# A transformer kernel on one core: five PSUM banks in one pool, and no filler matmuls on the identity

## The edit

Five banks (`turn`, `linear`, `hidden0`, `hidden1`, `probs`) become one pool `shared` of five, from which every PE step but `scores` and `values` takes the bank that comes first in the list of free ones. `scores` and `output` stay as they are. The filler step is gone, from the planner and from the PE's program. All priority tables have new numbers, and four estimated durations of the planner are new (`qk_sum` 1.3 to 1.45, `qk_root` 3.5 to 3.3, `qk_scale` 1.0 to 0.75, `qk_low` 1.75 to 1.9). So the order of the steps on each engine is another one. What each real step computes, and the instructions that it consists of, stay the same.

```
-GROUP_US = [-6.5, -554.0]
-ATT_BASE = [-3890.5, -875.0, -147.0, -2073.0, 1326.5, -859.0, 551.0, 1266.0]
-MLP_BASE = [374.5, 2507.0, -998.5, -79.5, -1090.5, -2655.5, 3581.0, -1914.5]
+GROUP_US = [81.0, -773.5]
+ATT_BASE = [-3878.0, -405.0, -957.5, -1640.5, 2687.5, -1074.0, -179.5, -267.0]
+MLP_BASE = [350.5, 2374.0, -1996.5, 607.5, -1990.0, -3083.5, 3844.0, -2502.5]
...
-BANK_KINDS = {"turn": ["turn"], "linear": ["linear"], "hidden": ["hidden0", "hidden1"],
-              "scores": ["scores"], "probs": ["probs"], "output": ["output"]}
+BANK_KINDS = {"shared": ["shared0", "shared1", "shared2", "shared3", "shared4"], "scores": ["scores"],
+              "output": ["output"]}
 BANKS = [b for kind in BANK_KINDS.values() for b in kind]
+KIND_OF = {b: kind for kind, banks in BANK_KINDS.items() for b in banks}
...
             add(("norm_turn", kind, n), "PE", 0.29, [("norm_apply", kind, n), prev(("norm_turn", kind), n)]
-                + [("modulated", c) for c in mods], "turn", at=a)
+                + [("modulated", c) for c in mods], "shared", at=a)
...
-            else:
-                if e == "PE" and len(orders["PE"]) - warmed < n_pe and any(free.values()):
...
-                        b = min((b for bs in free.values() for b in bs), key=lambda b: freed_at[b])
-                        orders["PE"].append(("warm", b, used[b]))
-                        busy["PE"], warmed = ("warm",), warmed + 1
...
-                free[b.rstrip("01")].append(b)
-                freed_at[b] = now
+                free[KIND_OF[b]].append(b)
...
-            def warm(b, t):
-
-                pe.wait_ge(consts_set, 1)
-                if t >= 1:
-                    pe.wait_ge(freed[b], t)
-                dst = ps_scores[0] if b == "scores" else psum[b]
-                pe.matmul(dst[:, 0:P], ident[:, :], ident[:, :], start=True, stop=True)
```

More of the change, by code:

```diff
@@ L89 @@
-MLP_SPAN = [-1198.5, 1936.5]
+    'Wfc1': 3607.0, 'Wg': 8987.0, 'Wkv': 3867.5, 'Wq': 9734.5, 'Wqkv': 2701.0, 'Wu': -1136.5, 'ada': 2871.0,
+    'tw1': 321.0, 'tw2': -1923.0}
+MLP_SPAN = [-2036.0, 2370.0]
 SHIFT = {
[L91 to L106, removed]
[3 rows of a table removed]
@@ new lines @@
+    'warm': 900.0, 'angles': -619.0, 'attn_copy': -47.0, 'cond_silu': 2919.5, 'cond_tanh': -646.0, 'down':
+    798.5, 'exp': 2722.5, 'fc1': -2274.5, 'gamma_load': -4731.5, 'gamma_store': 1399.0, 'gate': 664.0,
+    'gate_up': 2436.0, 'gelu': -3079.0, 'gelu_in': 2731.5, 'gelu_inner': 2741.5, 'head_clip': -802.5,
+    'head_exp': 1077.0, 'inv_copy': 1461.0, 'inv_spread': 170.0, 'inv_turn': -436.0, 'k_copy': 852.5,
+    'k_turn': -141.5, 'load': -1617.0, 'load_small': -1274.0, 'load_whole': 2005.0, 'load_x': -2368.5,
@@ new lines @@
+    'mask_add': -1578.0, 'modulate': 4533.5, 'modulated': -3842.5, 'norm_apply': -5802.0, 'norm_high':
+    -953.0, 'norm_low': 2059.5, 'norm_mod': 2024.0, 'norm_probs': -1088.5, 'norm_root': 7769.5,
+    'norm_stats': -4963.0, 'norm_turn': 99.5, 'probs_copy': -2482.0, 'probs_turn': -1207.0, 'project':
+    1091.0, 'q_copy': -2268.5, 'q_turn': 2105.5, 'qk1_copy': 3741.0, 'qk1_turn': -5696.0, 'qk_copy':
+    -1100.5, 'qk_high': -2675.5, 'qk_low': -1418.0, 'qk_product': -5816.0, 'qk_root': 3376.5, 'qk_scale':
@@ new lines @@
+    -1240.0, 'qk_square': -5146.0, 'qk_sum': 2837.5, 'qkv1_copy': -2793.0, 'qkv1_product': 3165.0,
+    'residual': -2405.0, 'residual_add': 1497.0, 'rope': 1727.0, 'row_inverse': 3051.5, 'row_max': -2497.5,
+    'scores': -1151.5, 'sines': 3874.0, 'store': 7205.5, 'sum_inverse': -3335.5, 'tanh': 2494.0, 'v_copy':
+    -5208.0, 'v_product': 858.5, 'values': 64.0, 'weight_high': 1055.0, 'weight_low': 234.5, ('norm_stats',
+    'a'): 555.0, ('norm_stats', 'm'): -1194.0, ('norm_root', 'a'): -1150.0, ('norm_root', 'm'): -1521.5,
@@ L243, in list_steps @@
                 w_ready = ("weight_low", CHUNK_AT[("Wqkv", 2)])
-                add(("qk_product", n), "PE", 1.55, [("norm_low", "a", n), w_ready, last_j.get(("qk", j))], "linear", at=a)
+                add(("qk_product", n), "PE", 1.55, [("norm_low", "a", n), w_ready, last_j.get(("qk", j))], "shared", at=a)
                 add(("qk_copy", n), "DVE", 0.6, [("qk_product", n), ("load_small",), last_j.get(("qk", j))], frees=("qk_product", n),
@@ L315, in list_steps @@
             add(("project", n), "PE", 0.95, [("attn_copy", n), ("load_whole", "Wproj" if layer == 0 else "Wo"), prev(("project",), n)]
-                + ([("gamma_load", pair)] if layer == 0 else []), "linear", at=g)
+                + ([("gamma_load", pair)] if layer == 0 else []), "shared", at=g)
             add(("residual", "a", n), "DVE", 0.335, [("project", n), prev(("residual", "a"), n)]
@@ L334, in list_steps @@
             w_ready = LAST_CHUNK["Wfc1"] if layer == 0 else CHUNK_AT[("Wu", 2 * (c // 2))]
-            add(key, "PE", 1.51, [("norm_low", "m", 2 * r + 1), ("weight_low", w_ready)] + o[-1:], "hidden", at=a)
+            add(key, "PE", 1.51, [("norm_low", "m", 2 * r + 1), ("weight_low", w_ready)] + o[-1:], "shared", at=a)
             if layer == 0:
@@ L348, in list_steps @@
             add(("down", n), "PE", 3.45, [done, ("load_whole", "Wfc2" if layer == 0 else "Wd"),
-                                        prev(("down",), n)], "linear", at=a)
+                                        prev(("down",), n)], "shared", at=a)
             add(("residual", "m", n), "DVE", 0.335, [("down", n), prev(("residual", "m"), n)]
@@ L468, in make_orders @@
         now, what, k = events.pop(0)
-        if what == 2:
-            busy["PE"] = None
-        elif what == 0:
+        if what == 0:
             busy[steps[k][0]] = None
@@ L1574, in down @@
                 ins.then_inc(full, 1)
[L1576 removed]
+            steps = {"modulate": modulate,
                      "norm_turn": norm_turn, "qk_product": qk_product, "v_product": v_product,
```

38 lines of the change are left out of this document (13 added, 25 removed), and 6 rows, old and new, of the table SHIFT.

## The program it belongs to

```
# layer 0: 16 heads of 16, cosine attention, gelu MLP of width 1024
ada = silu(cond) @ Wada.T + bada            # gamma1, gamma2, scale1, scale2, shift1, shift2
x = x + attn0(ln(x) * (scale1 + 1) + shift1) * gamma1
x = x + (gelu((ln(x) * (scale2 + 1) + shift2) @ Wfc1.T + bfc1) @ Wfc2.T + bfc2) * gamma2
# layer 1: 8 query heads of 32, one key/value head, rotary positions, gated MLP of width 1024
x = x + attn1(rms(x) * w1 * (1 + cond @ tw1.T)) @ Wo.T
h = rms(x) * w2 * (1 + cond @ tw2.T)
x = x + (silu(h @ Wg.T) * (h @ Wu.T)) @ Wd.T
```

## Where the time went without the edit

| | |
|---|---|
| median of 3 runs | 325.62 us (325.44 to 325.73) |
| the profiled execution, own time | 326.22 us |
| its span, first to last instruction | 324.3 us |
| mean granted TensorE clock in it | 0.968 |
| busy in the span | PE 297.7 us (92%), DVE 221.0 (68%), ACT 205.8 (63%), POOL 155.5 (48%) |
| filler matmuls (line 1406) | 202, 35.5 us of PE busy time |

### Its profile

How to read it: one execution, slowest core, us unless ns; L and a number is a source line. 1 busy time by engine, 2 the same in 40 slices (tenths; PEclk the granted TensorE clock), 3 DMA queues, 4 the chain that set the end, 5 groups by cost and what they waited for, 6 DMA issues and landing times.

```text
span 324.3 us, 7219 instructions
## 1 busy us (share of the span) xinstructions
PE 297.7 (92%) x2458; PEld 250.5 (77%) x2458; DVE 221.0 (68%) x535; ACT 205.8 (63%) x698; POOL 155.5 (48%) x289
## 2 busy tenths in 40 slices
PE   6999789899879889977998999999999999999986
PEld 6979567668757667756787787889878988898975
DVE  4864996799885797799768567774748863661431
ACT  3553799999987797885899845448654535531210
POOL 3728885778947725895423453642246231320000
PEclk9596987999999999999999999999999999999999
DMA  6997622020000100000000100000000000000000
GB/s 184 250 299 246 217 83 80 32 68 3 0 2 0 68 0 3 3 1 2 0 2 14 55 0 2 0 17 2 18 1 2 0 18 16 3 0 19 16 2 32
DMA packets 14035, 14.28 MB, mean 44 GB/s; under 512 B 1568, under 2 KB 12960, under 8 KB 14000
## 3 DMA queue, kind: packets, MB, share of 16 engines
q1 hardware_dynamic: 14000, 13.83, 14.0%
HBM read 12.76 MB, written 1.06 MB: 43 GB/s over the span
## 4 chain that ended last, share of the span: by engine, by line
PE 64%; DVE 18%; POOL 8%; issue 5%; ACT 2%; DMA 1%; SPq 1%; DVEq 0%; POOLq 0%; ACTq 0%
PE ps_linear L1572 16%; PE ps_hidden L1376 6%; PE ps_hidden L1378 6%; PE ps_hidden L1377 6%; PE ps_probs L1507 5%; DVE z L1264 3%; PE ps_linear L1542 3%; PE ps_output L1523 3%; DVE neg_max L1275 3%; PE ps_scores L1496 2%; PE ps_hidden L1396 2%; PE ps_scores L1406 2%; PE ps_linear L1376 2%; PE ps_scores L1491 2%; PE ps_turn L1412 2%
## 5 line engine op out<-in xcount | busy, mean ns | idle before, releaser
L986 ACT ACTIVATE z<-z,neg_max 128x128 f32<-128x128 f32 x128 | 49.6, 395 | 4.0 <-DVE neg_max L1275 4.0
L826 POOL TENSOR_TENSOR h_lo<-xn,h_hi 128x256 fp32r<-128x256 f32 x32 | 25.0, 783 | 36.7 <-ACT h_hi L950 36.6
L1006 ACT ACTIVATE probsT<-ps_probs 128x512 f32<-128x512 f32 x48 | 28.4, 591 | 16.9 <-PE ps_probs L1507 14.5
L1507 PE MATMUL ps_probs<-ident,z 128*128 128x128 f32 x192 | 30.9, 285 | 3.7 <-ACT probsT L1006 2.3
L1042 ACT ACTIVATE g_a<-ps_hidden 128x256 f32<-128x256 f32 x32 | 12.4, 386 | 32.1 <-PE ps_hidden L1378 31.0
L1572 PE MATMUL ps_linear<-WdT,g_h 128*128 128x256 f32 x128 | 29.4, 383 | 1.3 <-DVE g_h L1347 1.3
L1572 PE MATMUL ps_linear<-Wfc2T,g_h 128*128 128x256 f32 x128 | 29.3, 382 | 1.3 <-DVE g_h L1334 0.8
L880 POOL TENSOR_TENSOR z<-z,row_inv 128x512 f32<-128x512 f32 x16 | 17.1, 1067 | 27.8 <-DVE row_inv L1289 27.7
L1507 PEld LDWEIGHTS ps_probs<-ident,z 128*128 128x128 f32 x192 | 21.6, 142 | 8.0 <-ACT probsT L1006 3.4
L1572 PEld LDWEIGHTS ps_linear<-Wfc2T,g_h 128*128 128x128 f32 x128 | 23.7, 190 | 4.9 <-issue 1.1
L1572 PEld LDWEIGHTS ps_linear<-WdT,g_h 128*128 128x128 f32 x128 | 23.7, 190 | 4.8 <-issue 1.4
(11 more groups left out here) (171 smaller groups left out, 910.7 us busy)
## 6 DMA issues: line engine op xcount, KB each, us to landing
gamma<-gamma_scratch SPq DMA_DIRECT2D x8, 256.0 KB, 3.5
stage<-in_Wada SPq DMA_DIRECT2D x6, 256.0 KB, 4.9
X<-in_x SPq DMA_DIRECT2D x4, 256.0 KB, 3.8
stage<-in_Wqkv SPq DMA_DIRECT2D x4, 256.0 KB, 5.6
Wfc2T<-in_Wfc SPq DMA_DIRECT2D x1, 1024.0 KB, 7.1
stage<-in_Wfc SPq DMA_DIRECT2D x4, 256.0 KB, 3.6
WdT<-in_Wd SPq DMA_DIRECT2D x1, 1024.0 KB, 8.0
stage<-in_Wg SPq DMA_DIRECT2D x4, 256.0 KB, 2.6
```

The lines of the kernel that those rows point to most:

```text
L826: pool.tensor_tensor(h_lo[:, m, :, j * P:(j + 1) * P], h_full[:, m, j, :, :], h_hi[:, m, :, j * P:(j + 1) * P].bitcast(F32), ALU.subtract) ...
L986: ins = act.activation(z[:, d, u, :], z[:, d, u, :], ACT.Exp, bias=neg_max[:, d, u:u + 1], accum_out=head_sum[:, n % 2, t, u, b:b + 1])
L1006: act.activation(probsT[:, G % 2, :, :], bank_of(key)[:, :].rearrange("p (u q) -> p u q", u=4), ACT.Copy).then_inc(is_freed(key)[0], 1)
L1507: ins = pe.transpose(bank[:, u * P:(u + 1) * P], z[:, G % DEEP, u, :], ident[:, :])
```

## Measured

New time over old: 0.9878, so faster.

The changed kernel takes 321.11 us (median of 4 runs, 320.01 to 321.79) against 325.53 us of the kernel before beside it: a ratio of 0.9878, with a 95% interval of 0.9848 to 0.9909. The gain is 1.2%, or 4.0 us; the forecast was 2.2%, 318.4 us. (A ratio is formed from runs side by side and is not the quotient of the two medians, which are 4.4 us apart.) The time lies within the range, the direction is right, and the gain is a little over half of the forecast. The profiled execution has a span of 318.7 us.

A forecast was written before the change was run, and what follows sets the result against it. It took PE alone to bound the stage after 180 us and waits between engines the middle one. Terms -3.9 - 4.0 - 1.6 + 2.3 = -7.2 us gave 318.4 us, range 308 to 328, own range 314.5 to 322.5.

The forecast's parts named there:

- What bounds the kernel: Whole span: PE alone bounds after 180 us, no engine alone from 60 to 180; 62.1 us without useful PE work.
- the 97%: Sign, last stage: PE at least 97% busy after 180 us until the last pair of `down`s.
- 260 to 268 us: Sign, whole span: PE's busy time falls to this range once the filler is gone.
- Filler gone after 180, -3.9 us: Last stage: removing filler, with pool banks free, saves 3.9 us; ends -6.6 and 0.
- The pool, 60 to 180, -4.0 us: Middle stage: half of 8.1 us of PE's bank waits is saved, -4.0 us; ends 0 and -15.7.
- in the first stage, -1.6 us: Before 60 us: with a free bank the second `qk_product` starts 1.6 us earlier; ends 0 and -2.6.
- rival B: Middle stage: bank waits turn into waits for data, only the last stage gains; 324.0 us, chance 0.11.
- The clock, +2.3 us: Without filler, one more fall to half clock, place not sure, costs 2.3 us; ends 0 and +10.
- New order, 0: New priorities and estimates, all engines: priced at 0, since tables keep the same form and most signs.
- A: Rival, 60 to 180 us: new order fills PE's gaps with MLP work; 306.7 or 312.5 us, chance 0.20.
- C: Rival, before 180 us: without filler PE falls to half clock many times; about 330 us, chance 0.10.
- D: Rival, last rounds: a worse order brings attention later, giving the last stage waits; 328 to 332 us, chance 0.12.

The follow-up runs named there:

- l_pool_striplate: Kernel before with its real-step order kept, banks taken from a pool of five, and the 30 filler matmuls after 180 us removed: 320.64 us, ratio 0.9870.
- the two single runs: Kernel before, order kept: one run without the 30 filler matmuls after 180 us (324.51 us), one with only the five-bank pool (323.73 us).
- a_strip: Kernel before with all filler matmuls taken out; banks, tables and order of real steps kept: 331.65 us, ratio 1.0198.
- f_fill_180: Changed kernel, real steps and banks in place, with 78 filler matmuls put before steps up to 180 us, none after: 318.08 us, ratio 0.9802.
- The five replanned kernels: Planner run anew with various mixes of pool, new tables and filler, one with only noise on the old tables: 331.54 to 355.27 us.
- k_order_pool: Kernel before with order of all steps and 101 filler matmuls kept, only banks taken from a pool of five: 323.73 us, ratio 0.9942.

## Afterwards

### Why the prediction was nearly right

**What bounds the kernel.** Right: after 180 PE is busy for 131.29 of 138.7 us. That is 94.7% and not the 97% that were asked for, since three waits of 0.8 to 1.5 us stand there. Wrong was the size of the idle time: PE's real rows covered 272.3 and not 262.2 us, so that 52 us were to be had and not 62, with 9.4 and not 13.5 in the last stage. The sum's terms don't use the 62; the sign "260 to 268 us" for PE's busy time does, and failed.

**Filler gone after 180, -3.9 us.** Right in size and in mechanism, and the best of the terms: 3.6 us behind the marker in l_pool_striplate. That both filler and bank have to go was in the forecast ("both filler and wait go"), and the two single runs show it, with 1.2 and 0.5 us.

**The pool, 60 to 180, -4.0 us, and in the first stage, -1.6 us.** This is the step that failed: the terms are mis-sized. The bank waits were real and are gone, but "I take half" was too much. At unmoved order the pool gave 1.8 us in all by the medians, of which 0.5 us are behind the marker by the trace, so about 1.3 of the 5.6 us. Equal matmuls of the two traces say the same: 0.2 us won in the first stage, for which the sum had 1.6, and 1.0 us in the middle stage, for which it had 4.0. Two single traces can't settle these to the microsecond, but nothing in the runs reaches the terms' size. (In the changed kernel the second `qk_product` starts at 17.08 us and not at 18.37, so that its wait was real; at unmoved order the filler is still in front of it.) What was measured is nearer to rival B: waits for a bank became waits for data. The double-buffering sentence of the Trainium skill, "TensorE: Matmul & The Clock Gate", HAM oscillation section, which the prediction set aside, was the better guide for the first two stages. For the last stage, where PE alone is the bound, it was not: without the pool the late filler's removal gave only a third.

**The clock, +2.3 us.** The direction and the mechanism were right, the size a little low: with filler before 180 the changed kernel takes 318.08, without it 321.11, so 3.0 us (2.5 by the ratios). At the old order and banks taking out all filler cost 6.3 us (331.65 against 325.39), of which 5.4 are there at 106 us. That the term came out near is partly luck, since two errors in it offset each other. The working saw one stretch at half clock before and added one of 6.8 us; before had three recorded ones, and the changed kernel had 15 us more at half clock, worth more than two such falls: two new ones of 3.4 and 6.8 us and a longer one at 38 to 55. And the price of each was lower than the working's 2.3 to 3.4 us: 5.9 us for 25 us more at half clock in a_strip, 3.0 for 17 between f_fill_180 and the changed kernel, which is 1.2 to 1.6 us for each 6.8. Part of the slow work hid in waits.

**New order, 0.** At the same banks and nearly the same filler (78 and 71 matmuls) the new order gives 0.9802 and the old one 0.9870: about -2.2 us, but the intervals (to 0.9841, from 0.9825) touch, so that this part is likely and not shown. The five replanned kernels show how far from 0 this term could have been: +6 to +30 us. The reason given for it, that the tables keep their form and signs, was wrong; a change of 60 in entries up to 7000 cost 17 us. What kept the term small was, by all that the runs show, that the new tables fit their own plan, and the profile of before can't show that.

**The sum by the runs.** By ratios of 325.5 us: pool and late filler -4.2, new order -2.2, filler missing before 180 +2.5; together -3.9. That this is the -4.0 measured is no proof, since each part is the difference of two neighbours in a chain of kernels that leads from before to the changed one. The forecast had -9.5, 0 and +2.3. The time lies in the forecast's own range only with the new order's part: -4.2 + 2.5 = -1.7 would give 323.8 us, where rival B is. So that the forecast came true and not B is luck, as far as the -2.2 us are real.

**Rivals.** A is refuted. PE's rows before 180 read 144.7 us, above its mark of 140, but 34.6 us of real rows lie at half clock; and what it had left after 180 is 131.3 us against 134.9 of real rows before, 3.6 less and not the 15.7 that A had moved ahead. The mark was badly chosen: before, too, real rows covered 137.4 and not 131.5. B holds for the stages before 180. C is real, at about half of its price. D did not happen in this plan.

### What to carry to other kernels

Judge each part of such a change at a fixed order: in this kernel, where a planner lays out the instructions, each of five new plans moved the time by more than the parts did. A wait for a buffer was worth its length only where TensorE was the bound and nothing else stood in the gap; elsewhere the in-order list turned most of it into the next wait for data. Filler that keeps the clock up belongs where TensorE waits anyway and not in the stage that it bounds: here it was worth 3 us before 180, and cost about 2 behind. And don't subtract a line's busy time from its engine's where rows overlap: here it made the useful work 10 us too small.

### What the runs showed of the hardware

Two kernels with the same PE list up to 180 us (k_order_pool and l_pool_striplate) were 2.2 us apart at 210 us, and 2.5 us already at 20 us, with the granted clock changing at other moments. The times of single executions of the kernel before went from 323.60 to 327.46 us in these sessions, against 325.33 to 325.73 in the first runs. They go with the clock: of the 52 executions beside the experiments, the 8 with a mean granted clock of 0.989 have a mean span of 322.0 us and the 9 with 0.974 one of 324.5. By this 9.7 us more at half clock come with 2.4 us more, which is 1.7 us for each 6.8, an estimate near the 1.2 to 1.6 above. One trace can't tell 2 us of the clock from 2 us of a change.

The profile's clock column reads 1.00 until the first recorded change, while equal matmuls start 0.42 us apart before it and 0.23 us after. It hid the half clock of the first 17 us, and with it half of a_strip's loss.
